# A decoder kernel: normalised rows by ScalarE, parts of the maxima by GpSimd, FFN attention inverted on 16 columns

## The edit

The normalised rows are made by ScalarE as rstd * x + shift, where POOL makes the shift, -mean * rstd, in two more operations behind each inverse deviation. For each piece of the FFN layer POOL instead of VectorE splits the row maxima in two bf16 parts. In the FFN layer the output is transposed back to rows as in the other layers, inverted on 16 columns there, then transposed on TensorE, copied by ScalarE and projected by one product; the weights of that projection are no longer packed. The orders of the lists of TensorE and ScalarE are changed with it. The diff, without the declarations, the selector's constants and the weight's layout:

```diff
...
 
-                i, kinds = q % 2, 2 if player(q) == FFN else 1
+                i, kinds = q % 2, 2 if player(q) == FFN and norm_pair(q) is None else 1
                 pool.wait_ge(s_mv, q + 1)
...
                                         minus_half[:, 0:2 * kinds], ALU.pow).then_inc(s_rstd, 1)
+                pool.wait_ge(s_rstd, q + 1)
+                for s in range(2):
+                    last = nc.gpsimd.tensor_scalar(shift[:, i, s:s + 1], meanvar[:, i, s, 0:1],
+                                                   rstd[:, i, kinds - 1, s:s + 1], -1.0, ALU.mult, ALU.mult)
+                last.then_inc(s_shift, 1)
 
...
                                         ALU.subtract).then_inc(s_sub, 1)
+
+            def max_parts(b):
+                i, n = b % 2, b - FIRST_FFN
+                pool.wait_ge(s_mfree, 2 * (b - B) + 2)
+                wait(pool, s_mtr, n)
+                peak = rowmax[:, i, :].rearrange("p (g h) -> p g h", g=NG)
+                parts = maxparts[:].rearrange("p (g c) -> p g c", g=NG)
+                nc.gpsimd.tensor_copy(parts[:, :, 0:G], peak).then_inc(s_mhi, 1)
+                pool.wait_ge(s_mhi, n + 1)
+                nc.gpsimd.tensor_tensor(parts[:, :, G:2 * G], peak, parts[:, :, 0:G],
+                                        ALU.subtract).then_inc(s_mparts, 1)
 
...
                     subtract_maxes(b + 2, 1)
+                elif FIRST_FFN <= b + 2 < NB:
+                    pool.wait_ge(s_dve_const, 3)
+                    max_parts(b + 2)
                 if b == 2:
...
                 pe.wait_ge(s_out, b + 1)
-                if layer(b) == FFN:
-                    pe.wait_ge(s_sel, 2)
-                    last = mm(small[:, 0:2 * S], sum_row[:], outT[:, b % 2, :])
-                else:
-                    for two in range(2):
-                        last = tr(small[:, two * S:(two + 1) * S], outT[:, b % 2, two * S:(two + 1) * S])
+                for two in range(2):
+                    last = tr(small[:, two * S:(two + 1) * S], outT[:, b % 2, two * S:(two + 1) * S])
                 last.then_inc(s_otr, 1)
                 let_go["small"] = s_att, b + 1
 
             def attention_transposed(b):
                 claim("small")
-                pe.wait_ge(s_attr[b % 2], 16 * ((b - B) // 2 + 1))
-                tr(small[:, 0:S], att_rows[:, b % 2, :]).then_inc(s_atr, 1)
+                if layer(b) == CROSS:
+                    pe.wait_ge(s_attr[b % 2], 16 * ((b - B) // 2 + 1))
+                else:
+                    pe.wait_ge(s_att, b + 1)
+                tr(small[:, 0:S], (att_rows if layer(b) == CROSS else att)[:, b % 2, :]).then_inc(s_atr, 1)
                 let_go["small"] = s_attT, b - B + 1
 
             def out_projected(b):
                 claim("small")
-                if layer(b) == CROSS:
-                    pe.wait_ge(s_attT, b - B + 1)
-                    last = mm(small[:, 0:D], attT[:], wx["xo"][:])
-                else:
-                    pe.wait_ge(s_att, b + 1)
-                    for two in range(2):
-                        last = mm(small[:, 0:D], att_packed[:, b % 2, two * S:(two + 1) * S], wo_packed[:, two, :],
-                                  start=two == 0, stop=two == 1)
+                pe.wait_ge(s_attT, b - B + 1)
+                last = mm(small[:, 0:D], attT[:], wx["xo" if layer(b) == CROSS else "fo"][:])
                 last.then_inc(s_oproj, 1)
...
                         v_products(q + 2)
+                    elif c is not None:
+                        attention_transposed(c)
                     if b < NB:
                         less_maxes(b)
-                if c is not None and layer(c) == CROSS:
+                if c is not None and b < FIRST_FFN:
                     attention_transposed(c)
                 if b % 2 == 1 and CROSS_PAIR <= q + 3 < NP:
                     qk_products(q + 3)
                 if b % 2 == 0 and q + 3 < NP:
                     transposes(q + 3)
+                if b >= FIRST_FFN and values:
+                    attention_transposed(c)
                 if c is not None:
                     out_projected(c)
                 if projected_second(b) is not None:
+                    attention_transposed(projected_second(b))
                     out_projected(projected_second(b))
...
         def _(act):
+            def normalise(q):
+                i, j, first = q % 2, norm_pair(q), 2 * q % B
+                act.wait_ge(s_shift, q + 1)
+                if j is None:
+                    wait(act, s_t, q - 1)
+                    if q >= 2 and player(q - 2) == SELF:
+                        act.wait_ge(s_vself, q - 1)
+                kind = 1 if j is None and player(q) == FFN else 0
+                for s in range(2):
+                    src = (x_sb if j is None else y_sb)[:, first + s, :]
+                    dst = xn[:, i, s, :] if j is None else rows_out[:, 2 * j + s, 0:D]
+                    last = nc.scalar.activation(dst, src, ACT.Identity, bias=shift[:, i, s:s + 1],
+                                                scale=rstd[:, i, kind, s:s + 1])
+                last.then_inc(s_xn, 1)
+
             def take_hT(q):
...
                 wait(act, s_otr, b - 1)
-                if layer(b - 2) == FFN:
-                    act.wait_ge(s_att, b - 1)
                 nc.scalar.copy(outT[:, b % 2, :], work[:, 0:2 * S]).then_inc(s_out, 1)
...
 
-            for q in range(3):
-                take_selfT(q)
+            normalise(0)
+            normalise(1)
+            take_selfT(0)
+            normalise(2)
+            take_selfT(1)
+            take_selfT(2)
 
             for b in range(LAST_SLOT):
                 q, c = b // 2, projected_first(b)
+                if b % 2 == 0 and q + 3 < NP:
+                    normalise(q + 3)
+                if b in LAST_NORMS:
+                    normalise(NP + LAST_NORMS[b])
                 if b < FIRST_FFN:
...
                     take_out(b - 1)
-                if c is not None and layer(c) == CROSS:
+                later = b % 2 == 0 and FIRST_FFN <= b and q + 2 < NP
+                if c is not None and not later:
                     take_attT(c)
+                if FIRST_FFN <= b < NB:
+                    exponentials(b, 0)
                 if b % 2 == 1 and CROSS_PAIR <= q + 3 < NP:
                     take_qk(q + 3)
-                if FIRST_FFN <= b < NB:
-                    exponentials(b, 0)
                 if b % 2 == 0 and q + 3 < NP:
                     if player(q + 3) == SELF:
                         take_selfT(q + 3)
                     else:
                         take_hT(q + 3)
+                if c is not None and later:
+                    take_attT(c)
                 if FIRST_FFN <= b < NB:
                     exponentials(b, 1)
+                if projected_second(b) is not None:
+                    take_attT(projected_second(b))
                 if b in LAST_NORMS:
...
                     dve.wait_ge(s_res, 2 * q - B + 2)
-                wait(dve, s_rstd, q - 1)
+                wait(dve, s_xn, q - 1)
+                wait(dve, s_mv, q)
                 if FFN_PAIR <= q - 2 < NP:
...
                 last.then_inc(s_mv, 1)
-
-            def normalise(q):
-                i, j, first = q % 2, norm_pair(q), 2 * q % B
-                dve.wait_ge(s_mv, q + 1)
-                dve.wait_ge(s_rstd, q + 1)
-                if j is None:
-                    wait(dve, s_t, q - 1)
-                    if q >= 2 and player(q - 2) == SELF:
-                        dve.wait_ge(s_vself, q - 1)
-                kind = 1 if j is None and player(q) == FFN else 0
-                for s in range(2):
-                    src = (x_sb if j is None else y_sb)[:, first + s, :]
-                    dst = xn[:, i, s, :] if j is None else rows_out[:, 2 * j + s, 0:D]
-                    last = nc.vector.scalar_tensor_tensor(out=dst, in0=src, scalar=meanvar[:, i, s, 0:1],
-                                                          in1=rstd[:, i, kind, s:s + 1].to_broadcast([128, D]),
-                                                          op0=ALU.subtract, op1=ALU.mult)
-                last.then_inc(s_xn, 1)
 
...
                         dve.wait_ge(s_sub, 2 * (b - 2 - B) + half + 1)
+                    else:
+                        dve.wait_ge(s_mparts, b - 2 - FIRST_FFN + 1)
                     nc.vector.tensor_reduce(peak, banks.rearrange("p g (h k) -> p (g h) k", k=S),
                                             AX.X, ALU.max).then_inc(s_mfree, 1)
-
-            def max_parts(b):
-                i, n = b % 2, b - FIRST_FFN
-                dve.wait_ge(s_mfree, 2 * (b - B) + 2)
-                wait(dve, s_mtr, n)
-                peak = rowmax[:, i, :].rearrange("p (g h) -> p g h", g=NG)
-                parts = maxparts[:].rearrange("p (g c) -> p g c", g=NG)
-                nc.vector.tensor_tensor(parts[:, :, 0:G], peak, peak, ALU.max).then_inc(s_mhi, 1)
-                dve.wait_ge(s_mhi, n + 1)
```

(36 more changed lines are left out.)

## The program it belongs to

```python
def attn(q, k, v, bias=0):                  # 16 heads of 8 in each batch
    w = softmax(q @ k.T / sqrt(8) + bias)   # the self layer is causal
    return w @ v
def norm(x):
    return (x - mean(x)) / sqrt(var(x) + 1e-5)
x = x + attn(norm(x))                                     # self layer, no weights
h = norm(x)
x = x + attn(h @ Wq.T + bq, ctx @ Wk.T + bk, ctx @ Wv.T + bv, bias) @ Wo.T + bo
y = norm(x)                                               # FFN layer
hn = norm(y) * g1 + b1
x2 = y + attn(hn @ wq + bq, hn @ wk + bk, hn @ wv + bv) @ wo + bo
hn2 = norm(x2) * g2 + b2
e = argmax(hn2 @ gate_w + gate_b)
out = x + x2 + relu(hn2 @ w1[e] + b1[e]) @ w2[e] + b2[e]
```

## Baseline

| what | before |
|---|---|
| time, median of 3 runs (lowest to highest) | 486.3 us (486.16 to 488.32) |
| profiled execution: time, span of its trace | 488.22 us, 486.5 us |
| busy PE, DVE, ACT, POOL | 341.3, 311.7, 168.7, 233.2 us |
| mean granted clock of TensorE | 0.87 |
| normalised rows on VectorE (L977), 48 | 47.1 us, 1020 ns each |
| reciprocal of 256 columns (L1046), 16 | 28.0 us, 1751 ns each |
| reciprocal of 16 columns (L1052), 32 | 8.2 us, 257 ns each |
| chain that ended last: PE, DVE, issue | 42%, 29%, 11% of the span |

### One profiled run, no edit

The page is one execution under the profiler, slowest core; times in us unless marked ns, Lnnn a source line. Parts: engine busy times, 40 slices in busy tenths (PEclk is TensorE's granted clock), DMA queues, the critical chain, the costliest instruction groups (busy, mean ns, idle before and its releaser), DMA issues.

```text
span 486.5 us, 9839 instructions
## 1 busy us (share of the span) xinstructions
PE 341.3 (70%) x3483; PEld 223.6 (46%) x3483; DVE 311.7 (64%) x672; ACT 168.7 (35%) x310; POOL 233.2 (48%) x271
## 2 busy tenths in 40 slices
PE   1698887577678779677876867785787650049994
PEld 0244443244456546446543434443445440039994
DVE  6324423788998898898665686567776734017774
ACT  1256554243243344334323322332333300015552
POOL 5742431454775577598645326144121213714554
PEclk9999999797898898889888897889888955559998
DMA  5004433023575585412118940000000000332431
GB/s 155 23 3 136 126 98 98 12 71 90 123 178 120 116 190 123 83 18 23 13 17 226 279 142 1 1 1 1 1 1 2 1 0 32 108 87 65 107 94 26
DMA packets 67039, 36.42 MB, mean 75 GB/s; under 512 B 36253, under 2 KB 56864, under 8 KB 66992
## 3 DMA queue, kind: packets, MB, share of 16 engines
q1 hardware_dynamic: 57040, 15.85, 15.4%
q10 hardware_dynamic: 8448, 16.78, 12.1%
q0 software_dynamic: 1504, 3.16, 1.8%
HBM read 28.55 MB, written 7.69 MB: 74 GB/s over the span
## 4 chain that ended last, share of the span: by engine, by line
PE 42%; DVE 29%; issue 11%; POOL 4%; ACT 2%; DMA 1%; DVEq 0%; POOLq 0%; ACTq 0%
PE pair_banks L555 23%; DVE xn L977 7%; PE work_bank L555 6%; DVE att_packed L1046 5%; DVE biased L1002 5%; PE small_bank L555 4%; PE pair_banks L558 4%; POOL routed_rows L538 3%; DVE rowmax L1009 3%; DVE rowmax L1015 2%; PE work_bank L558 2%; DVE att_packed L1048 1%; PE small_bank L558 1%; DVE vaug L987 1%; PE small_bank L678 1%
## 5 line engine op out<-in xcount | busy, mean ns | idle before, releaser
L858 ACT ACTIVATE probs<-pair_banks 128x1024 f32<-128x1024 f32 x96 | 95.5, 1024 | 106.0 <-PE pair_banks L555 59.5
L416 POOL TENSOR_TENSOR biased<-biased,rowmax 128x1024 f32<-128x1024 f32 x32 | 60.6, 1898 | 51.4 <-DVE rowmax L1009 51.4
L382 POOL TENSOR_SCALAR vareps<-meanvar 128x2 f32<-128x2 f32 x32 | 7.1, 223 | 113.8 <-DVE meanvar L962 113.6
L555 PE MATMUL pair_banks<-k_lane,qT 32*128 32x512 f32 x256 | 46.1, 795 | 11.2 <-issue 6.9
L555 PE MATMUL work_bank<-probs,vaug 128*32 128x128 f32 x1536 | 53.0, 279 | 0.6 <-ACT hn2T L874 0.6
L977 DVE SCALAR_TENSOR_TENSOR xn<-x_sb,meanvar,rstd 128x128 f32<-128x128 f32 x48 | 47.1, 1020 | 8.0 <-issue 5.5
L1015 DVE TENSOR_REDUCE rowmax<-pair_banks 128x8 f32<-128x1024 f32 x32 | 38.9, 1216 | 19.4 <-PE pair_banks L555 19.4
L555 PEld LDWEIGHTS work_bank<-probs,vaug 128*32 128x32 f32 x1536 | 39.8, 111 | 13.0 <-issue 10.1
L558 PE MATMUL work_bank<-ident,xn 128*128 128x128 f32 x46 | 11.3, 334 | 49.0 <-DVE xn L977 46.3
L1002 DVE TENSOR_TENSOR biased<-pair_banks,bias_in 128x1024 f32<-128x1024 f32 x32 | 38.8, 1212 | 8.6 <-PE pair_banks L555 5.6
L558 PEld LDWEIGHTS pair_banks<-ident,biased 128*128 128x128 f32 x256 | 33.6, 162 | 21.0 <-issue 18.1
(11 more groups left out here) (144 smaller groups left out, 608.8 us busy)
## 6 DMA issues: line engine op xcount, KB each, us to landing
bias_in<-in_w SPq DMA_DIRECT2D x16, 256.0 KB, 7.3
routed_rows<-filler SPq DMA_DIRECT2D x2, 1028.0 KB, 9.6
vaug<-routed_rows SPq DMA_DIRECT2D x23, 64.5 KB
biased<-routed_rows SPq DMA_DIRECT2D x23, 64.0 KB, 2.1
ctx_in<-in_ctx SPq DMA_DIRECT2D x8, 128.0 KB, 5.0
att_scratch<-att SPq DMA_DIRECT2D x16, 64.0 KB, 5.9
att_rows<-att_scratch SPq DMA_DIRECT2D x16, 64.0 KB, 2.1
routed_rows<-filler SPq DMA_DIRECT2D x1, 899.5 KB, 12.1
```

The costliest lines, as they stand in the source:

```text
L416: nc.gpsimd.tensor_tensor(v, v, rowmax[:, b % 2, 8 * half:8 * half + 8].unsqueeze(2).to_broadcast([128, 8, S]), ALU.subtract).then_inc(s_s ...
L555: return nc.tensor.matmul(o, lhsT, rhs, start=start, stop=stop, **kw)
L858: nc.scalar.activation(probs[:, b % 2, 2 * half:2 * half + 2, :], pair("exp", b, half), ACT.Exp, scale=1.0 if layer(b) == CROSS else SCALE ...
```

## On the chip

Faster: a run takes 11.1% less time than it did.

| what | before | after |
|---|---|---|
| time, median of 10 runs each (lowest to highest) | 487.97 us (485.67 to 491.23) | 434.12 us (431.31 to 435.19) |
| ratio, with its 95% interval | 1 | 0.889 (0.886 to 0.892) |
| profiled execution: time, span | 488.22 us, 486.5 us | 434.25 us, 432.5 us |

The kernel became faster by 53.9 us, more than the 32 us of the sum and outside the range. Three lines of the page of after: the busy time of the engines, the normalised rows, now on ScalarE, and the reciprocal on 16 columns, now for all 48 pieces.

The account below looks back on a forecast made before the run. VectorE was taken to bound the cross layer, TensorE and VectorE waiting in turn the FFN layer. 18 + 24 - 5 - 3 - 2 = 32 us less than 486.3 gave about 454; predicted 455 us, between 442 and 470.

Parts of the forecast that it names:

- the 32 us of the sum: Whole kernel: 18 + 24 - 5 - 3 - 2 = 32 us less than 486.3, so about 454 us.
- the forecast of 18 us for the cross layer: Cross layer: two normalisations, 3.72 us, leave VectorE's chain; 2.2 us less for each of 8 pairs, 18 us.
- that of 19 for the FFN layer: FFN layer: 24 us gained by the narrower inversion, less 5 us for the new way over ScalarE.
- a loss of 2 us forecast for the start: Start: ScalarE is given a second normalisation ahead of the first copy, which loses 2 us.
- one of 3 for the last normalisations: Last slots: two more POOL operations behind the power of 0.72 us cost the last normalisations 3 us.
- its own limit of 3.4: Cross layer: TensorE, busy 13.7 of each 17.1 us, leaves about 3.4 us at most to be had per pair.
- 24 us for the narrower inversion: FFN layer: reciprocal on 16 columns instead of 256, with its product, saves 1.6 us for each of 15 batches.
- 5 us back for the way over ScalarE: FFN layer: in six even slots the copy comes behind other ScalarE work, some 0.8 us more waiting each.
- its strongest rival: Even slots: ScalarE waits for POOL's shift, delaying exponentials 2 us in 24 pairs; time near 490 us; chance of slower 0.05.

## Review

### Why the prediction was right in its direction and wrong in its size

**The main cause.** The kernel went from 487.97 to 434.12 us, and two parts of the change made nearly all of it. In the cross layer VectorE's normalisations had waited for operations of POOL (GpSimd), 1.8 us each in place of 0.34, and held each pair of slots; on ScalarE they don't wait. In the FFN layer the reciprocal on 256 columns and its product had made TensorE wait ahead of the transposition of the maxima, 13.9 us from 285 to 365 us of before against 2.9 us from 255 to 315 us of after, and with the waits its clock fell. With the normalised rows alone put back on VectorE the kernel took 458.47 us, 24.4 more: by the two profiled executions, whose spans differ by 22.8 us, 32 us more in the cross layer and 5 in the FFN layer, less 11 that the self layer and 3 that the end got back. With the FFN attention alone put back (inverted on 256 columns, two projections) it took 457.47 us, 23.4 more, nearly all in the FFN layer. The sum forecast was 32 us, the measured gain 53.9. Stretch by stretch, the forecast of 18 us for the cross layer became 32.6 and that of 19 for the FFN layer 32.3; a loss of 2 us forecast for the start became 9.5, and one of 3 for the last normalisations shows as 1.4 behind the last slot's copy.

**Cross layer: the mechanism was right, the limit was wrong.** The prediction said that the two normalisations, 3.72 us of a pair of slots of 17.1 us, leave the chain, but that TensorE, busy for 13.7 us of each pair, leaves at most 3.4 us to be had; it counted 2.2 for each of 8 pairs, 18 us. Measured: the pair at full rate went to 12.8 us, 4.2 less, and the layer gained 32.6 us. The step that failed is the taking of TensorE's busy time for a floor. It was measured at a granted clock of 0.90, and it was smaller when the waits had gone: after the change TensorE was busy for 46.51 of 50 us at a clock of 1.00, which is 11.9 of each 12.8 us. Of the 2.0 us that the forecast missed in such a pair, 1.2 lie within its own limit of 3.4 and 0.8 beyond it. The clock alone doesn't make the gain, though. In one run the normalised rows were on VectorE and TensorE made each piece's outputs a second time in the cross layer, so that it had more work: two pairs at a clock of 1.00 in which the normalisations still took 3.66 us took 16.7 us each, against 17.0 without the added work, and the layer took 167.0 us, against 169.6 without it and 137.1 after the change. Nor is the gain even: the first two pairs of the cross layer gained 4.6 and 3.3 us, the next five 4.2 to 4.6, and the last two only 1.1 each.

**What the 3.72 us were.** Not work: the same operation took 0.34 us where it was undisturbed. With the rows put back on VectorE it had a median of 1.82 us in the cross layer, and in the kernel before every end of such an operation that the timeline shows there lies 0.14 to 0.15 us behind the end of a POOL operation. The form with one tensor and two scalars waited just as well (median 1.70 us, 456.83 us in all). The Trainium skill, in SBUF — State Buffer, section Who interferes with whom, states that a VectorE instruction with two SBUF inputs contends with a GpSimd instruction that reads SBUF, that single-tensor forms which can use both ports may do so too, and that ScalarE waits for nobody. The traces agree: 1.82 and 1.70 us on VectorE, 0.48 to 0.52 us for each on ScalarE. The statistics, which read the same rows in the same stretch of before, took 274 to 283 ns and did not wait, though POOL's operations of 1.9 us ran beside them.

**The new limit is POOL.** A pair of cross slots after the change is a chain of POOL's operations, 12.76 us, the two new shift operations (0.50 us) among it and one wait of 0.7 us for VectorE's row maximum. The prediction looked at TensorE for the next limit and not at POOL, which had been busy for 37.08 of 50 us before the change and was for 46.02 after. TensorE is then just as busy, so that POOL is the limit is read from the chain and not from a run with less work on POOL. The last two pairs, which gained little, bear it out: there POOL's chain also holds work for the FFN layer, the making of its input rows (1.59 us) and a mask of the queries (1.85 us) among it, and a pair takes 16.0 us, with POOL busy for 15.57 of the 16 us from 184 to 200 us.

**FFN layer: a term was left out.** The prediction counted 24 us for the narrower inversion and 5 us back for the way over ScalarE, 19 in all, and read the slot as a sum of durations. The layer gained 32.3 us. What the sum lacked is that a wait of TensorE also makes its next products slower: with the FFN attention of before, the granted clock in that layer was 0.89 and a product with the value weights took 450 ns; with the outputs made twice in the wait, which adds work and takes nothing away, they were 1.00 and 300 ns, and the kernel fell from 457.47 to 448.99 us. So 8.5 us of the 23.4 that this part is worth, net of the added work, could be had by the clock alone. The other 15 us, the distance from there to the changed kernel, whose clock was 1.00 from 255 to 315 us too, answer to the 19 forecast; the 5 us for the way over ScalarE were not measured by themselves. The levels are 1.2 and 2.4 GHz, and a mean of 0.89 is a mixture of both. The Trainium skill, in TensorE: Matmul & The Clock Gate, section HAM oscillation — how this bites in real kernels, tells of a kernel whose waits between bursts of products, for DMA there, slow the clock again and again; the run agrees, with its 0.89 and 1.00.

**What else the FFN layer gained.** 9.3 us of its gain stay when its attention is put back. Normalising on VectorE costs the FFN layer 5 us of these (112.7 against 107.5), a term that the prediction did not have; the other 4 were not traced to a part. The prediction had booked a loss of 3 us for the last normalisations, and with the rows on VectorE again the stretch behind the last slot's copy was 3.4 us shorter, so that term was about right. The parts of the maxima, put back alone, gave 436.07 us, 2 us more than after and not told from it for sure. The two single undoings make 47.8 of the 53.9 us; how the last 6 divide between the maxima and the parts acting together was not settled.

**The start: right sign, too small.** The prediction took off 2 us for the start, and named as its strongest rival that ScalarE, working in order, would wait for POOL's shift at the head of the even slots. The self layer's first dozen slots lost 9.5 us, and the cross and FFN layers hid it. ScalarE did wait there: its normalisations in after, from 20 to 100 us (counts, durations in ns; then idle us, times), show it:

```profile
L847 ACT ACTIVATE xn<-x_sb,shift,rstd x16: 478/491/515, 22.7 to 91.1; 128x128 f32<-128x128 f32 x16
...
  POOL shift L384: 12.4, 5
```

With the normalised rows on VectorE the twelfth copy of the outputs began at 72.1 us in place of 83.5: there VectorE needs only 0.34 us for each, and the move costs more than it gives. How much of the 11 us is the wait for the shift and how much ScalarE's own added work was not separated.

### What to carry to other kernels

When an operation of VectorE takes several times its shortest duration, lay its end beside the ends of POOL's operations: if they coincide, the time is a wait, and an engine that doesn't wait for POOL may save it, here ScalarE with 0.48 to 0.52 us for each. A busy time of TensorE read at a granted clock under 1 is no floor: it was 13.7 us of a pair at 0.90 and 11.9 at 1.00. Ask which engine has the next longest list of work for one round of the loop. Where the clock falls behind a TensorE wait, add to the wait what the clock gives back, here 8.5 us beside 15. The same move cost the self layer 11 us; a kernel that moves the operation only in the stages where it waits was not run.

### What the runs showed of the hardware that was not expected

More work for TensorE made a kernel faster: the 16 products of the outputs made a second time in each FFN slot, over a bank already written, took the granted clock from 0.89 to 1.00 and the time from 457.47 to 448.99 us. And the one-tensor form of a VectorE operation, with both scalars taken from a partition's own columns, waited for POOL like the two-input form, 1.70 against 1.82 us in the median, where it took 0.34 us in the self layer.
